# Causal attention inside a one-core language-model tower: the masks move from TensorE to VectorE and GpSimd, ScalarE rounds the steps below the diagonal

## The chip, the cores and the metric

One Trainium2 chip, one of its cores. The metric is the device time of one execution in microseconds (us); less is better. PE is TensorE, DVE VectorE, ACT ScalarE, POOL GpSimd, SP SyncE.

## What is computed

The program is a whole tower: token and position embeddings, four layers of a state-space mixer, a causal attention with a low-rank key/value projection, and a routed feed-forward layer of eight experts. Tokens: 2 sequences of 2048, width 256. The change is in the attention, whose reference is

```python
latent_kv = x @ w_kv_down                       # 256 -> 128
kv = latent_kv @ w_kv_up
k, v = (kv[..., :HD], kv[..., HD:])             # 16 heads of 64
q = (x @ w_q).reshape(Bx, Tx, N_HEAD, HEAD_SIZE)
att = jnp.einsum('bqhd,bkhd->bhqk', q, k) * scale
causal = jnp.tril(jnp.ones((Tx, Tx), dtype=bool))
att = jnp.where(causal, att, -jnp.inf)
att = jax.nn.softmax(att, axis=-1)
y = jnp.einsum('bhqk,bkhd->bqhd', att, v)
return y.reshape(Bx, Tx, HD) @ w_out
```

## The kernel before

Five stages follow each other: `build_token_mixer` (0 to some 930 us), `build_latent` (to 977), `build_attention` (to 3107), `build_router`, `build_routed`. Each engine runs its own program in order, and the engines meet at semaphores alone. Most stages are loops (`Fori`) on every engine, whose bodies are unrolled rounds. Semaphores of a stage are given back at its end and not cleared.

**Jobs.** Attention has 8 pairs of heads, 2 sequences, 2 heads a pair: 32 jobs of one head and one sequence. A loop body holds four jobs (`hh` = 0 to 3) and runs seven times; one job stands ahead of the loop and four behind it. While job g runs, the projections, splits and row maxima of job g + 1 are woven into its steps (`weave`): even `hh` projects values ("v", at steps 13, 15, 17, 19), odd `hh` projects queries and keys ("proj", at steps 0 to 10).

**Steps.** Scores are held transposed, keys on the partitions: a step is one key block of 128 by one query block of 512. With 4 query blocks there are 40 steps, of which 16 (indices 0 to 3, 8 to 11, 20 to 23, 36 to 39) are on the diagonal and compute 512, 384, 256 or 128 columns; the other 24 are full. In loop s every engine handles `scores` of step s + 4 (`LAG`), and PE also `values` of step s:

- PE `scores`: two products of fp32r halves into `ps_s` (ring of two), and on the diagonal a third, L1270, which adds `mask_kq` (-1e30 above the diagonal) through the identity.
- ACT: `e = exp(ps_s)`, L1169.
- POOL: `e_hi` = `e` rounded to fp32r, L1081.
- DVE: `e_lo = e - e_hi`, L1246, four steps of five; POOL does the fifth, L1070.
- PE `values`: v_hi e_hi, v_hi e_lo, v_lo e_hi into `ps_o`, L1281 to L1283. It waits for `e_lo` ahead of all three.

**Maxima.** The softmax subtracts an approximate row maximum. For each of 40 tiles of 128 queries by up to 512 keys, PE computes the product once more, L1343, with queries on the partitions, into `ps_max` (ring of three); on the 16 diagonal ones L1346 adds `mask_qk`. DVE reduces each (L1227) into `part_max`, and per block of 512 queries `max_end` reduces again (L1233) and writes the negative twice (L1239). PE turns it to a row (L1357), ACT copies it into `q_hm` (L1160), where it is an extra row of the contraction, so the scores come out with the maximum subtracted.

**Splits** of q and k of the next job, in four pieces c: ACT L1154 to L1156 round, DVE L1212 and L1215 subtract, POOL L1093 copies. They come at steps 2, 5, 8, 11 of odd jobs and 0, 2, 4, 6 of even ones. The first maximum of a block waits for them.

The order on each engine is that of the code: on ACT a step's splits stand ahead of its exponential, on DVE ahead of its maxima and its `e_lo`, on POOL the split of step s + 3 ahead of the rounding of step s + 4.

Of the kernel before, what the change touches and what calls it, by code (L numbers as in the profile page):

```python
# [5 lines left out]
P = 128  # L6
# [31 lines left out]
def build_token_mixer(nc, d, h_out):  # L38
# [37 lines left out]
    with ExitStack() as ctx:  # L76
# [3 lines left out]
        def sem(name):  # L80
            return ctx.enter_context(nc.semaphore(name))
# [584 lines left out]
def build_latent(nc, d, rows_in, x_t, c_t):  # L666
# [7 lines left out]
    with ExitStack() as ctx:  # L674
# [46 lines left out]
        def _(pool):  # L721
# [6 lines left out]
            with pool.Fori(0, GROUPS // PAR) as rnd:  # L728
# [7 lines left out]
        def _(dve):  # L736
# [23 lines left out]
            with dve.Fori(0, GROUPS // PAR) as rnd:  # L760
                for i in range(PAR):
                    row_stats(rnd * PAR + i, i, (rnd + 1) * 16)
                    if i % 2 == 1:
                        normalise(rnd * PAR + i - 1, i - 1)
                        normalise(rnd * PAR + i, i)

        @block.tensor
        def _(pe):
# [4 lines left out]
            with pe.Fori(0, GROUPS // PAR) as rnd:  # L773
# [21 lines left out]
        def _(act):  # L795
            act.sem_inc(x_ready.sem, x_ready.start)
            act.sem_inc(c_ready.sem, c_ready.start)
            with act.Fori(0, GROUPS // PAR) as rnd:
# [14 lines left out]
def build_attention(nc, d, x_t, c_t, o_t, sums):  # L813
# [35 lines left out]
    S_RING, E_RING, O_RING, MAX_RING = 2, 5, 2, 3  # L849
    assert NS % E_RING == 0 and NS % S_RING == 0 and NQB % O_RING == 0 and LAG < E_RING  # L850

    with ExitStack() as ctx:
# [30 lines left out]
        row_max = sb("at_row_max", [P, NQT])  # L883
# [52 lines left out]

        def split_done(g, s):

            turn, slot = divmod(s, E_RING)
            if slot == E_RING - 1:  # L940
                return e_split_pool.sem, e_split_pool.done(g, turn + 1)
            return e_split_dve.sem, e_split_dve.done(g, (E_RING - 1) * turn + slot + 1)
# [43 lines left out]
        def run(eng, job):  # L986
# [6 lines left out]
            with eng.Fori(0, PAIRS - 1) as rnd:  # L993
# [7 lines left out]
        def _(sp):  # L1001
# [21 lines left out]
            with sp.Fori(0, PAIRS - 1) as rnd:  # L1023
# [15 lines left out]
        def _(pool):  # L1039
            start(pool, [q_hi2, e_rounded, e_split_pool, v_rounded])  # L1040
            pool.memset(ident_f[:], 0.0).then_inc(zeroed, 1)
            pool.memset(ident_b[:], 0.0).then_inc(zeroed, 1)
            pool.memset(mask_qk[:], 0.0).then_inc(zeroed, 1)
            pool.memset(mask_kq[:], 0.0).then_inc(zeroed, 1)
            pool.memset(zeros[:], 0.0).then_inc(zeroed, 1)
            pool.wait_ge(zeroed, 5)
            for m in (ident_f, ident_b):
                pool.affine_select(out=m[:], in_=m[:], compare_op=ALU.not_equal, fill=1.0, base=0,
                                   pattern=[[-1, P]], channel_multiplier=1).then_inc(masks_set, 1)

            pool.affine_select(out=mask_qk[:], in_=mask_qk[:], compare_op=ALU.is_ge, fill=MASKED, base=0,
                               pattern=[[-1, P]], channel_multiplier=1).then_inc(masks_set, 1)
            pool.affine_select(out=mask_kq[:], in_=mask_kq[:], compare_op=ALU.is_ge, fill=MASKED, base=0,
                               pattern=[[1, P]], channel_multiplier=-1).then_inc(masks_set, 1)
            pool.memset(part_max[:], LOWEST).then_inc(masks_set, 1)

            def job(g, hh, rnd, more, runs):
# [5 lines left out]
                for s in range(NS):  # L1063
                    on, sn = ahead(s, LAG - 1)
                    if (more if on else runs) and sn % E_RING == E_RING - 1:
                        qb, kc = STEPS[sn]
                        off = max(0, kc - KPQ * qb) * P
                        pool.wait_ge(e_rounded.sem, e_rounded.done(g + on, sn + 1))
# [5 lines left out]
                    if (more if on else runs):  # L1074
# [33 lines left out]
        def _(act):  # L1108
            start(act, [proj_drained, v_drained, turned_drained, q_hi, k_hi, k_dup, e_ready, o_copied])
            act.wait_ge(masks_set, 5)  # L1110
            act.wait_ge(zeroed, 5)
# [11 lines left out]
            def job(g, hh, rnd, more, runs):  # L1123
# [7 lines left out]
                for s in range(NS):  # L1131
# [31 lines left out]
                    if (more if on else runs):  # L1163
# [6 lines left out]
                                       scale=SCALE).then_inc(e_ready.sem, 1)  # L1170
                    if runs and s in ENDS:
# [9 lines left out]
        def _(dve):  # L1181
            start(dve, [los, max_read, max_step, e_split_dve, v_split])

            dve.wait_ge(zeroed, 5)
# [14 lines left out]
            def job(g, hh, rnd, more, runs):  # L1199
# [6 lines left out]
                for s in range(NS):  # L1206
                    for what, n, c in todo[s]:
# [15 lines left out]
                        elif what == "max":  # L1223
# [3 lines left out]
                            dve.tensor_reduce(part_max[:, i, u:u + 1], ps_max[n % MAX_RING][:, 0:w], AX.X,  # L1227
                                              ALU.max).then_inc(max_read.sem, 1)
                        elif what == "max_end":
# [3 lines left out]
                            dve.tensor_reduce(row_max[:, ts], part_max[:, ts, :], AX.X,  # L1233
                                              ALU.max).then_inc(max_step.sem, 1)
                            dve.wait_ge(max_step.sem, max_step.done(g + 1, 3 * c + 1))

                            dve.wait_ge(turned.sem, turned.done(g, c + 1))
                            for col in (0, HD):
                                dve.tensor_scalar(minus_max[:, ts, col], row_max[:, ts], -1.0, None,  # L1239
                                                  ALU.mult).then_inc(max_step.sem, 1)  # L1240
                    on, sn = ahead(s, LAG - 1)
                    if (more if on else runs) and sn % E_RING < E_RING - 1:
                        qb, kc = STEPS[sn]
                        off = max(0, kc - KPQ * qb) * P
                        dve.wait_ge(e_rounded.sem, e_rounded.done(g + on, sn + 1))
# [7 lines left out]
        def _(pe):  # L1253
            start(pe, [proj_full, v_full, turned, max_full, s_full, pv_done])
            def scores(g, s, h):
# [11 lines left out]
                diagonal = kc >= KPQ * qb  # L1267
                mm = pe.matmul(out[:, off:], k_lo[h][:, keys], q_hm[h][:, queries], start=False, stop=not diagonal)  # L1268
                if diagonal:
                    mm = pe.matmul(out[:, off:off + P], ident_b[:], mask_kq[:], start=False, stop=True)  # L1270
                mm.then_inc(s_full.sem, 1)

            def values(g, s, h, b):
# [1044 lines left out]
```

## Time and profile before

| | us |
|---|---|
| median of 3 runs | 3585.61 (3583.16 to 3590.05) |
| the profiled execution, its own time | 3585.78 |
| its span, first to last instruction | 3583.7 |
| attention, first to last matmul | 981 to 3107 |

Shares of the span: PE 89% busy, DVE 79%, POOL 53%, ACT 47%. Matmuls overlap each other in the records (a 512-column fp32r one is shown as 0.39 us, and the next starts 0.23 us later), so PE's rate is read from starts. The idle time in brackets is that of the engine just before the instruction, and behind the arrow stands what released it. "issue" is time in which nothing shown was waited for.

### The profile page before, as it was taken

The page shows a single profiled execution, that of the slowest core. Times are in us where ns is not written, and L with a number is a line of the kernel's source. Part 1 is how long each engine was busy: PE and PEld are TensorE (multiplying, and loading weights), DVE is VectorE, ACT ScalarE, POOL GpSimd, SP SyncE. Part 2 cuts the span into 40 slices and gives each one's busy share as a digit, 9 for nine tenths or more (in the row PEclk, how much of TensorE's full clock was granted, in tenths as well). Part 3 has the DMA queues.
Part 4 walks back from the last instruction along what each step waited for, and adds up shares of the span by engine and source line. Part 5 has one row for each costly group of instructions (what it writes and reads, how often), then busy time and mean ns, then how long its engine had stood idle before and what let it go on. Part 6 is the DMA issues. An engine that isn't in the chain of part 4 may idle for free. (4 is left out here: it accounts for less than half of the span.)

```text
span 3583.7 us, 59464 instructions
## 1 busy us (share of the span) xinstructions
PE 3184.6 (89%) x15286; PEld 2239.2 (62%) x15286; DVE 2817.8 (79%) x5066; ACT 1671.0 (47%) x3047; POOL 1883.7 (53%) x2365
## 2 busy tenths in 40 slices
PE   6999899989589989999999999999999999788387
PEld 4666666666356666666666666666666666466276
DVE  6988888988587887887887788788778888655654
ACT  4444444444245545545545545545545555300154
POOL 3545545454345666665666565666656656600154
PEclk9999999999789999999999999999999999899599
DMA  3000000000100000000000000000000000243144
GB/s 118 24 7 24 1 19 12 7 7 1 63 4 12 10 10 12 10 10 13 9 10 13 9 10 13 10 9 14 9 10 13 9 10 10 79 148 108 55 111 100
DMA packets 70845, 100.52 MB, mean 28 GB/s; under 512 B 16224, under 2 KB 48224, under 8 KB 70240
## 3 DMA queue, kind: packets, MB, share of 16 engines
q1 hardware_dynamic: 52320, 74.24, 6.9%
q0 software_dynamic: 7680, 12.72, 1.8%
q10 hardware_dynamic: 10496, 9.51, 0.8%
q8 instruction: 145, 2.38, 0.3%
q14 instruction: 204, 1.67, 0.1%
HBM read 62.50 MB, written 33.95 MB: 27 GB/s over the span
## 5 line engine op out<-in xcount | busy, mean ns | idle before, releaser
L1081 POOL TENSOR_SCALAR at_e_hi<-at_e 128x512 fp32r<-128x512 f32 (+3 forms) x1280 | 829.1, 654 | 716.2 <-ACT at_e L1169 563.1
L1169 ACT ACTIVATE at_e<-at_ps_s 128x512 f32<-128x512 f32 (+3 forms) x1280 | 673.6, 531 | 639.0 <-PE at_ps_s L1268 316.0
L1227 DVE TENSOR_REDUCE at_part_max<-at_ps_max 128x1 f32<-128x512 f32 (+3 forms) x1280 | 754.7, 603 | 158.3 <-PE at_ps_max L1346 84.1
L1246 DVE TENSOR_TENSOR at_e_lo<-at_e,at_e_hi 128x512 fp32r<-128x512 f32 (+3 forms) x1024 | 724.1, 713 | 45.0 <-POOL at_e_hi L1081 39.9
L1343 PE MATMUL at_ps_max<-at_k_hh,at_q_hl 128*128 128x512 f32 (+3 forms) x1280 | 538.2, 435 | 68.0 <-DVE at_part_max L1227 47.4
L1281 PE MATMUL at_ps_o<-at_e_hi,at_v_hi 128*66 128x512 f32 (+3 forms) x1280 | 499.6, 390 | 15.7 <-DVE at_e_lo L1246 14.1
L1266 PE MATMUL at_ps_s<-at_q_hl,at_k_hh 128*128 128x512 f32 (+3 forms) x1280 | 479.4, 375 | 25.3 <-issue 20.4
L1268 PE MATMUL at_ps_s<-at_q_hm,at_k_lo 128*128 128x512 f32 (+3 forms) x1280 | 473.8, 370 | 0.0
L1283 PE MATMUL at_ps_o<-at_e_hi,at_v_lo 128*66 128x512 f32 (+3 forms) x1280 | 467.1, 365 | 0.0
L1282 PE MATMUL at_ps_o<-at_e_lo,at_v_hi 128*66 128x512 f32 (+3 forms) x1280 | 466.8, 365 | 0.0
L1070 POOL TENSOR_TENSOR at_e_lo<-at_e,at_e_hi 128x512 fp32r<-128x512 f32 (+2 forms) x256 | 333.6, 1303 | 47.2 <-POOL at_e_hi L1081 38.2
L430 DVE SCALAR_TENSOR_TENSOR tm_u<-tm_xin,tm_conv_w,tm_u 128x512 f32<-128x512 f32 x384 | 318.7, 851 | 44.2 <-ACT tm_xin L331 35.0
L1343 PEld LDWEIGHTS at_ps_max<-at_k_hh,at_q_hl 128*128 128x128 f32 x1280 | 250.7, 197 | 160.3 <-DVE at_part_max L1227 73.3
L1266 PEld LDWEIGHTS at_ps_s<-at_q_hl,at_k_hh 128*128 128x128 f32 x1280 | 246.0, 192 | 129.7 <-issue 24.8
L1268 PEld LDWEIGHTS at_ps_s<-at_q_hm,at_k_lo 128*128 128x128 f32 x1280 | 245.5, 192 | 39.6
L579 PE MATMUL tm_ring_a<-tm_x_hi,tm_w_in_hi 128*128 128x512 f32 x512 | 221.5, 433 | 45.3 <-DVE tm_x_lo L492 26.0
L611 PE MATMUL tm_ring_d<-tm_w_out,tm_u 128*128 128x256 f32 x1024 | 231.9, 383 | 6.8 <-POOL tm_u L309 6.6
L1283 PEld LDWEIGHTS at_ps_o<-at_e_hi,at_v_lo 128*66 128x66 f32 x1280 | 177.9, 139 | 92.8 <-issue 4.1
L1282 PEld LDWEIGHTS at_ps_o<-at_e_lo,at_v_hi 128*66 128x66 f32 x1280 | 180.2, 141 | 72.9 <-issue 11.1
L1281 PEld LDWEIGHTS at_ps_o<-at_e_hi,at_v_hi 128*66 128x66 f32 x1280 | 184.7, 144 | 57.7 <-DVE at_e_lo L1246 30.7
L611 PEld LDWEIGHTS tm_ring_d<-tm_w_out,tm_u 128*128 128x128 f32 x1024 | 195.3, 192 | 39.0 <-POOL tm_u L309 8.1
L284 POOL TENSOR_TENSOR tm_rstd<-tm_var_eps,tm_minus_half 128x4 f32<-128x4 f32 x32 | 33.6, 1051 | 336.7 <-DVE tm_var_eps L469 336.7
(252 smaller groups left out, 5769.5 us busy)
## 6 DMA issues: line engine op xcount, KB each, us to landing
attention_t<-at_o_sb SPq DMA_DIRECT2D x128, 128.0 KB
ro_o_slab<-attention_t SPq DMA_DIRECT2D x8, 2048.0 KB, 10.9
ex_w_up<-in_w_up SPq DMA_DIRECT2D x8, 768.0 KB, 4.1
ex_w_dn<-in_w_dn SPq DMA_DIRECT2D x8, 768.0 KB, 5.9
tm_done<-in_w_in SPq DMA_DIRECT2D x8, 512.0 KB, 4.9
h_mixed<-tm_done SPq DMA_DIRECT2D x8, 512.0 KB, 2.8
la_rows<-h_mixed SPq DMA_DIRECT2D x8, 512.0 KB, 4.5
ro_rows<-h_mixed SPq DMA_DIRECT2D x8, 512.0 KB, 5.2
```

The source lines that it names most:

```text
L611: mm = pe.matmul(ring_d[n % D_RING][:, j, :], y[:, c, t * P:(t + 1) * P], w_out[:, l, c, :], start=(c == 0), stop=(c == IC - 1))
L1070: pool.tensor_tensor(e_lo[sn % E_RING][:, off:], e[sn % E_RING][:, off:], e_hi[sn % E_RING][:, off:].bitcast(F32), ALU.subtract).then_inc( ...
L1081: pool.tensor_scalar(e_hi[sn % E_RING][:, off:], e[sn % E_RING][:, off:], 1.0, 1.0, ALU.mult, ALU.mult).then_inc(e_rounded.sem, 1)
L1169: act.activation(e[sn % E_RING][:, off:], ps_s[sn % S_RING][:, off:], ACT.Exp, scale=SCALE).then_inc(e_ready.sem, 1)
L1227: dve.tensor_reduce(part_max[:, i, u:u + 1], ps_max[n % MAX_RING][:, 0:w], AX.X, ALU.max).then_inc(max_read.sem, 1)
L1246: dve.tensor_tensor(e_lo[sn % E_RING][:, off:], e[sn % E_RING][:, off:], e_hi[sn % E_RING][:, off:].bitcast(F32), ALU.subtract).then_inc(e ...
L1266: pe.matmul(out[:, off:], k_hh[h][:, keys], q_hl[h][:, queries], start=True, stop=False)
L1268: mm = pe.matmul(out[:, off:], k_lo[h][:, keys], q_hm[h][:, queries], start=False, stop=not diagonal)
L1281: pe.matmul(out[:, off:], v_hi[b][:, kc, h, :], e_hi[i][:, off:], start=(kc == 0), stop=False)
L1282: pe.matmul(out[:, off:], v_hi[b][:, kc, h, :], e_lo[i][:, off:], start=False, stop=False)
L1283: pe.matmul(out[:, off:], v_lo[b][:, kc, h, :], e_hi[i][:, off:], start=False, stop=(s in ENDS)).then_inc(pv_done.sem, 1)
L1343: mm = pe.matmul(out[:, 0:w], q_hl[hn][:, i * P:(i + 1) * P], k_hh[hn][:, u * QB:u * QB + w], start=True, stop=not diagonal)
```

## The change

1. The two masks through PE go. The diagonal maxima become one DVE operation that adds a mask in bf16 (now 512 columns wide, its last 128 holding the triangle) while it takes the maximum, and writes the sum back to PSUM. On the diagonal steps POOL sets the upper triangle of `e` to zero (128x128 `affine_select`) ahead of its rounding, in place.
2. On the 24 steps below the diagonal ACT computes the exponential a second time, straight into `e_hi` with its rounding, and POOL makes `e_lo`. On the 16 diagonal ones POOL rounds and DVE makes `e_lo`. A score buffer is free after the second exponential where there are two.
3. `values` takes its two e_hi products first and waits for `e_lo` ahead of the third alone.
4. `max_end` is one operation: a negated reduce into the one column that the next job uses.
5. Every `Fori` gets `hint_back_edge=True`, a branch hint at the top of each iteration for the branch that closes it.
6. The router's POOL program first clears the 44 semaphores of the token mixer.

```diff
+    DIAGONAL = [kc >= KPQ * qb for qb, kc in STEPS]
+    BELOW = [s for s in range(NS) if not DIAGONAL[s]]
+    ACT_ROUNDS = BELOW
+    POOL_SPLITS = ACT_ROUNDS
...
-            with eng.Fori(0, PAIRS - 1) as rnd:
+            with nc.Fori(0, PAIRS - 1, engines=(eng.engine,), hint_back_edge=True) as rnd:
...
 POOL
-                    if (more if on else runs) and sn % E_RING == E_RING - 1:
+                    if (more if on else runs) and sn in POOL_SPLITS:
...
+                        pool.wait_ge(e_ready.sem, e_ready.done(g + on, sn + 1))
+                        pool.wait_ge(pv_done.sem, pv_done.done(g + on, sn + 1 - E_RING))
+                        pool.wait_ge(*rounded(g + on, sn))
                         pool.tensor_tensor(e_lo[sn % E_RING][:, off:], e[sn % E_RING][:, off:], ...
...
-                    if (more if on else runs):
+                    if (more if on else runs) and sn not in ACT_ROUNDS:
...
+                        if DIAGONAL[sn]:
+                            block_e = e[sn % E_RING][:, off:off + P]
+                            pool.affine_select(out=block_e, in_=block_e, compare_op=ALU.is_ge, fill=0.0, base=0,
+                                               pattern=[[1, P]], channel_multiplier=-1).then_inc(e_masked.sem, 1)
+                            pool.wait_ge(e_masked.sem, e_masked.done(g + on, so_far(sn, ON_DIAGONAL)))
                         pool.tensor_scalar(e_hi[sn % E_RING][:, off:], e[sn % E_RING][:, off:], 1.0, 1.0, ...
...
 ACT
                         act.activation(e[sn % E_RING][:, off:], ps_s[sn % S_RING][:, off:], ACT.Exp,
                                        scale=SCALE).then_inc(e_ready.sem, 1)
+                        if sn in ACT_ROUNDS:
+                            act.wait_ge(pv_done.sem, pv_done.done(g + on, sn + 1 - E_RING))
+                            act.activation(e_hi[sn % E_RING][:, off:], ps_s[sn % S_RING][:, off:], ACT.Exp,
+                                           scale=SCALE).then_inc(e_rounded_act.sem, 1)
...
 DVE
+                            if u == i // KPQ:
+                                found = ps_max[n % MAX_RING][:, 0:w]
+                                dve.tensor_tensor_reduce(
+                                    out=found, in0=found, in1=mask_qk[:, QB - w:], scale=1.0, scalar=LOWEST, op0=ALU.add, op1=ALU.max,
+                                    accum_out=part_max[:, i, u:u + 1]).then_inc(max_read.sem, 1)
+                            else:
...
-                            dve.tensor_reduce(row_max[:, ts], part_max[:, ts, :], AX.X,
-                                              ALU.max).then_inc(max_step.sem, 1)
...
-                            for col in (0, HD):
-                                dve.tensor_scalar(minus_max[:, ts, col], row_max[:, ts], -1.0, None,
-                                                  ALU.mult).then_inc(max_step.sem, 1)
+                            dve.tensor_reduce(minus_max[:, ts, (1 - hn) * HD], part_max[:, ts, :], AX.X, ALU.max,
+                                              negate=True).then_inc(max_step.sem, 1)
...
-                    if (more if on else runs) and sn % E_RING < E_RING - 1:
+                    if (more if on else runs) and sn not in POOL_SPLITS:
...
 PE
-                pe.wait_ge(e_ready.sem, e_ready.done(g, s + 1 - S_RING))
+                pe.wait_ge(*scores_free(g, s - S_RING))
...
-                if diagonal:
-                    mm = pe.matmul(out[:, off:off + P], ident_b[:], mask_kq[:], start=False, stop=True)
...
+                pe.wait_ge(*rounded(g, s))
+                pe.matmul(out[:, off:], v_lo[b][:, kc, h, :], e_hi[i][:, off:], start=(kc == 0), stop=False)
+                pe.matmul(out[:, off:], v_hi[b][:, kc, h, :], e_hi[i][:, off:], start=False, stop=False)
                 pe.wait_ge(*split_done(g, s))
...
-                            if diagonal:
-                                mm = pe.matmul(out[:, w - P:w], ident_b[:], mask_qk[:], start=False, stop=True)
...
 router, POOL
+            for s in over:
+                pool.sem_clear(s)
```

## Rows read from the trace of the kernel before

**Rows 1.** Busy time by stretch: PE, PEld, DVE, ACT, POOL, then clock, DMA share, GB/s.
```profile
1697.00:1702.00 5.00, 4.80 (x28) 2.92 (x27) 4.84 (x9) 4.69 (x9) 3.25 (x5) 1.00 0.12 27
...
3066.38:3106.50 40.12, 39.48 (x200) 26.83 (x198) 25.39 (x29) 20.66 (x40) 37.36 (x45) 1.00 0.06 14
2000.00:3000.00 1000.00, 945.35 (x4801) 636.51 (x4800) 811.74 (x1427) 529.07 (x1002) 611.38 (x820) 0.98 0.04 10
```

**Rows 2.** Timeline of one loop below the diagonal (start, duration, engine, line).
```profile
1736.75 1.85 POOL L1070 TENSOR_TENSOR at_e_lo<-at_e,at_e_hi 128x512 fp32r<-128x512 f32 x1 [0.18 <-POOL at_e_hi L1081]
1737.23 0.39 PE L1266 MATMUL at_ps_s<-at_q_hl,at_k_hh 128*128 128x512 f32 x1
...
1738.62 0.40 PE L1266 MATMUL at_ps_s<-at_q_hl,at_k_hh 128*128 128x512 f32 x1
```

**Rows 3.** Groups by line and shape, 1050 to 3000: busy us, mean ns, idle before.
```profile
L1227 DVE TENSOR_REDUCE at_part_max<-at_ps_max 128x1 f32<-128x512 f32 x832 | 561.2, 682 | 90.2 <-PE at_ps_max L1343 60.8 <-PE at_ps_max L1346 23.0
L1246 DVE TENSOR_TENSOR at_e_lo<-at_e,at_e_hi 128x512 fp32r<-128x512 f32 x655 | 533.1, 814 | 20.9 <-POOL at_e_hi L1081 18.8
L1169 ACT ACTIVATE at_e<-at_ps_s 128x512 f32<-128x512 f32 x832 | 492.0, 595 | 396.2 <-PE at_ps_s L1268 286.0 <-PE at_ps_s L1270 73.7 <-DVE at_e_lo L1246 34.0
...
L1070 POOL TENSOR_TENSOR at_e_lo<-at_e,at_e_hi 128x512 fp32r<-128x512 f32 x179 | 262.4, 1466 | 31.4 <-POOL at_e_hi L1081 27.5 <-POOL at_q_hm L1093 3.9
...
L1310 PE MATMUL at_ps_m<-x_t,at_w_q 128*128 128x512 f32 x240 | 115.0, 602 | 2.2 <-issue 1.4
```

**Rows 4.** Branches of attention's loop: least, median, longest ns, first and last start.
```profile
L993 PEldq COMPARE_BRANCH  x7: 76/3342/3636, 1290.0 to 2875.4; - x7
```

**Rows 5.** Timeline of PE with both masks, 384-column step.
```profile
1287.89 0.33 PE L1268 MATMUL at_ps_s<-at_q_hm,at_k_lo 128*128 128x384 f32 x1
...
1288.07 0.23 PE L1270 MATMUL at_ps_s<-at_mask_kq,at_ident_b 128*128 128x128 bf16 x1
...
1288.11 0.48 PE L1343 MATMUL at_ps_max<-at_k_hh,at_q_hl 128*128 128x512 f32 x1
...
1288.43 0.23 PE L1346 MATMUL at_ps_max<-at_mask_qk,at_ident_b 128*128 128x128 bf16 x1
...
1288.47 0.37 PE L1281 MATMUL at_ps_o<-at_e_hi,at_v_hi 128*66 128x384 f32 x1
```

**Rows 6.** Waits from 1050 to 3000: us in total, times, longest.
```profile
PEld at_ps_max L1343 <- DVE at_part_max L1227: 62.1, 78, 1.7
...
PEld at_ps_o L1281 <- DVE at_e_lo L1246: 25.3, 54, 1.3
```

**Rows 7.** Start of an even job: the stretch by engine, then its timeline.
```profile
1690.10:1697.00 6.90, 5.00 (x21) 3.64 (x19) 5.28 (x9) 5.54 (x10) 3.56 (x5) 0.75 0.19 50
...
1692.26 1.05 ACT L1169 ACTIVATE at_e<-at_ps_s 128x512 f32<-128x512 f32 x2
...
1692.88 0.32 PE L1343 MATMUL at_ps_max<-at_k_hh,at_q_hl 128*128 128x128 f32 x1 [1.90 <-DVE at_k_lo L1215]
...
1694.40 0.63 PE L1266 MATMUL at_ps_s<-at_q_hl,at_k_hh 128*128 128x512 f32 x1
...
1694.97 1.40 POOL L1070 TENSOR_TENSOR at_e_lo<-at_e,at_e_hi 128x512 fp32r<-128x512 f32 x1 [0.28 <-POOL at_q_hm L1093]
...
1695.27 1.66 DVE L1215 TENSOR_TENSOR at_k_lo<-at_k_raw,at_k_hh 64x512 fp32r<-64x512 f32 x1
```

**Rows 8.** Single lines nearest to the new operations: least, median, longest ns.
```profile
L430 DVE SCALAR_TENSOR_TENSOR tm_u<-tm_xin,tm_conv_w,tm_u x384: 737/752/1750, 26.0 to 899.2; 128x512 f32<-128x512 f32 x192
...
L726 POOL TENSOR_SCALAR_AFFINE_SELECT la_ident<-la_ident x1: 292/292/292, 939.9 to 939.9; 128x128 f32<-128x128 f32 x1
...
L1048 POOL TENSOR_SCALAR_AFFINE_SELECT at_ident_f<-at_ident_f x1: 459/459/459, 979.6 to 979.6; 128x128 f32<-128x128 f32 x1
```

**Rows 9.** Timeline: a POOL split and DVE's v_lo side by side.
```profile
1728.30 1.29 POOL L1070 TENSOR_TENSOR at_e_lo<-at_e,at_e_hi 128x512 fp32r<-128x512 f32 x1
1728.37 1.77 DVE L1220 TENSOR_TENSOR at_v_lo<-at_v_raw,at_v_hi 128x512 fp32r<-128x512 f32 x1 [0.52 <-POOL at_v_hi L1102]
```

**Rows 10.** POOL's semaphore increments in the mixer; then the router's start.
```profile
L255 POOLq EVENT_SEMAPHORE  x4: 17/17/17, 0.8 to 1.0; - x4
...
3114.83 1.15 ACT L1721 ACTIVATE ro_spread<-ro_spread_f 128x512 fp32r<-128x512 f32 x2 [7.52 <-POOL ro_spread_f L1505]
3115.03 2.25 DVE L1626 TENSOR_SCALAR cc_dist_mod<-cc_dist 128x128 int32<-128x128 int32 x1 [9.27 <-POOL cc_cand_bits L1514]
```

More of the change, by code:

```diff
@@ L772, in _ @@
             pe.wait_ge(w_down_in, 16)
[L773 removed]
+            with nc.Fori(0, GROUPS // PAR, engines=(pe.engine,), hint_back_edge=True) as rnd:
                 for i in range(PAR):
@@ L935, in build_attention, with so_far, rounded, scores_free @@
         block = ctx.enter_context(nc.Block())
+        def so_far(s, chosen):
+            jobs, within = divmod(s, NS)
+            return jobs * len(chosen) + sum(1 for x in chosen if x <= within)
         def split_done(g, s):
[L939 to L942, printed above, removed]
+            if s % NS in POOL_SPLITS:
+                return e_split_pool.sem, e_split_pool.done(g, so_far(s, POOL_SPLITS))
+            return e_split_dve.sem, e_split_dve.done(g, s + 1 - so_far(s, POOL_SPLITS))
+        def rounded(g, s):
+            if s % NS in ACT_ROUNDS:
+                return e_rounded_act.sem, e_rounded_act.done(g, so_far(s, ACT_ROUNDS))
+            return e_rounded_pool.sem, e_rounded_pool.done(g, s + 1 - so_far(s, ACT_ROUNDS))
+        def scores_free(g, s):
+            if s % NS in ACT_ROUNDS:
+                return rounded(g, s)
+            return e_ready.sem, e_ready.done(g, s + 1)
         def projects_values(hh, rnd, runs):
@@ L1022, in _ @@
             load_v(0)
-            with sp.Fori(0, PAIRS - 1) as rnd:
+            with nc.Fori(0, PAIRS - 1, engines=(sp.engine,), hint_back_edge=True) as rnd:
                 for hh in range(HEADS_PER_ROUND):
@@ L1262, in scores @@
                     pe.wait_ge(q_hi2.sem, q_hi2.done(g, qb + 1))
-                pe.wait_ge(e_ready.sem, e_ready.done(g, s + 1 - S_RING))
+                pe.wait_ge(*scores_free(g, s - S_RING))
                 out = ps_s[s % S_RING]
                 pe.matmul(out[:, off:], k_hh[h][:, keys], q_hl[h][:, queries], start=True, stop=False)
-                diagonal = kc >= KPQ * qb
-                mm = pe.matmul(out[:, off:], k_lo[h][:, keys], q_hm[h][:, queries], start=False, stop=not diagonal)
-                if diagonal:
-                    mm = pe.matmul(out[:, off:off + P], ident_b[:], mask_kq[:], start=False, stop=True)
-                mm.then_inc(s_full.sem, 1)
+                pe.matmul(out[:, off:], k_lo[h][:, keys], q_hm[h][:, queries], start=False,
+                          stop=True).then_inc(s_full.sem, 1)
             def values(g, s, h, b):
@@ L1900, in run @@
         def run(eng, step):
-            with eng.Fori(0, E // 2 - 1) as rnd:
+            with nc.Fori(0, E // 2 - 1, engines=(eng.engine,), hint_back_edge=True) as rnd:
                 for i in range(2):
@@ L1970, in _ @@
             gather(1, 1)
-            with pool.Fori(0, E // 2 - 1) as rnd:
+            with nc.Fori(0, E // 2 - 1, engines=(pool.engine,), hint_back_edge=True) as rnd:
                 for i in range(2):
```

103 lines of the change are left out of this document (49 added, 54 removed).

## The prediction

> **What bounds the kernel now.** I read the page first, then the stretches by engine, the timeline of single loops, and the waits. The page has TensorE (PE) busy 89% of the span, and attention is 60% of it. Inside attention PE is busy 94.5%, VectorE (DVE) 81%, GpSimd (POOL) 61%, ScalarE (ACT) 53% [rows 1]. Busy time says little on PE, whose matmuls overlap, so I count starts. A clean loop below the diagonal starts six 512-column matmuls in 1.39 us (1737.23 to 1738.62), 0.232 us each [rows 2]; a narrower one costs by its columns, 0.174 at 384. A job (one head of one sequence) has 40 steps. With no stall and no mask it would cost: 24 steps x 6 x 0.232 = 33.4 us; the diagonal steps and tiles, four each of 512, 384, 256 and 128 columns (0.232 + 0.174 + 0.116 + 0.058 = 0.58), 6 x 4 x 0.58 = 13.9; query projections 115.0 us over 29.5 jobs = 3.9 [rows 3], keys half of that and values as keys, 7.8 in busy time, 7 without its overlap; the turns of the maxima, 16 of 128 columns, 0.9. Together 55.3. Six loop bodies of four jobs lie between the first and the last branch, 1290.0 to 2875.4, so a job takes 66.1 us [rows 4]. PE loses 10.8 a job: more the change can't win there.
>
> Where it goes, per job. (a) Masks: L1268 to L1270 to L1343 takes 0.18 + 0.04 where 0.174 is due, L1343 to L1346 to L1281 0.32 + 0.04 where 0.232 is [rows 2, 5]. A pair costs 0.17, sixteen pairs 2.8; with the weight loads squeezed around them 3.1. (b) The taken branch that closes the loop holds PE 3.34 us in the median, the one not taken 0.076 [rows 4]: 0.8. (c) Waits on DVE in mid-job: maximum buffer 62.1 and e_lo 25.3 over 29.5 jobs [rows 6]: 3.0. (d) The rest, 3.9: smaller waits, above all the start of even jobs, where PE idles 1.90 us for k_lo and then runs at its lower level (granted clock 0.75 over 1690.1 to 1697.0; a 512-column matmul takes 0.63 us instead of 0.40) [rows 7, 2]. So DVE's queue is the second bound: L1227 and L1246 at 682 and 814 ns apiece [rows 3].
>
> **The change, part by part**, per job.
>
> PE: 32 mask matmuls go. About a quarter lie where PE waits anyway, so of 3.1 I take 2.4. `values` puts its two e_hi products ahead of the one that needs e_lo, so that wait starts 0.46 later.
>
> DVE: 19 of its full splits (24 x 4/5) go, 19 x 0.81 = -15.5; some 3 narrow ones come from POOL, +1.5. Eight small operations on four columns go; I leave them out, their waits are part of (d). Sixteen maxima become a masked reduce with its sum written back, an operation that no row shows. Below, it costs the reduce itself, 682 ns at 512 columns, no change. Above, it is a reduce and a two-input pass (L430, 752 ns [rows 8]): +0.45 over the widths, +7. I take +1, nearest to one pass. DVE goes from 54 to 41 us, 47 at worst. Cover is gone if it is 47 and the extra falls where the ring of three maximum buffers is full: then (c) stays.
>
> ACT: 24 second exponentials of 595 ns, of which back to back 0.46 is a slot (two in 1.05) [rows 3, 7]: +11, from 35 to 46. Behind them on its queue wait L1154 to L1156, and for those DVE's splits, PE's maxima and POOL's q_hm. In 1697 to 1702 ACT is busy 4.69 of 5.00 us [rows 1]. The four doubled steps at a job's start come just before that stretch, where ACT idles; I take half of 4 x 0.46 as new delay in every second job: +0.5. A score buffer is held for two exponentials, some 1.1 of the 2.8 us (two loops) until its next use: hidden.
>
> POOL: before, 40 roundings and 8 splits; after, 16 roundings, 16 selects, 24 full splits. The split takes 1466 ns in the mean [rows 3] and 1.29 at its best beside DVE [rows 9]; with fewer DVE splits I take 1.33: 32. Diagonal roundings 16 x 0.5 = 8. A 128x128 select takes 292 ns alone, 459 beside DVE [rows 8]; with the wait for its end 0.5: 8. q_hm and v's share 4. Sum 52 of some 61 us, 85%: not the bound, but next in line. In the twelve steps in a row below the diagonal PE needs 1.39 each and POOL 1.33: it keeps up. In the last job, 40.12 us with POOL busy 37.36 [rows 1], it is level with PE: no gain there.
>
> Of (c) and (d), 6.9, the waits in mid-job go, 3.0 less what the masked reduce and POOL's locks leave: I take 2.7. The chain at a job's start (L1154, L1212, L1215, first maximum) stays, and the lower clock behind it, since none of its links is changed [rows 7].
>
> Hints: in attention ACT and DVE catch up while PE is held, so of 3.34 I take 2.9, six times, and 3 for the mixer's one. No row shows a hint; bounds 0 and 7 x 3.34 = 23. I take 20.
>
> The router: POOL clears 44 semaphores first. Four increments start within 0.2 us [rows 10], so 0.07 each, 3 us; nothing hides them, since ACT (L1721) and DVE (L1626) wait for POOL's patterns there [rows 10], and the reciprocal for PE stands behind in DVE's queue. +3. At attention's start two selects of 0.46 fewer [rows 8]: -1.
>
> Sum: 31 jobs x (2.4 + 2.7 - 0.5) = 143; hints 20; -2: **161 us**. Own time 3585.8 (span 3583.7), median of the runs 3585.6: **3425 us**. A measurement can tell about 0.2% from no change.
>
> **Rivals.**
> 1 (forecast, 0.53): as above, 3370 to 3480.
> 2. Nearly all stalls go, as they come from DVE's queue: 31 x (3.1 + 6) + 20 = 302, 3284; half of (d) kept, 3330. For: DVE falls from 54 to 41. Against: the chain at a job's start. 0.13.
> 3. ACT and POOL pace the loop. POOL's splits cost 1.47 as now, select and rounding with contention 1.2 a step: 35 + 19 + 4 = 58 us, and the start chain slips the full 4 x 0.46 and more. A job takes 63 to 64: 31 x 2.3 + 15 = 86, **3500**. For: ACT at 94% in 1697 to 1702. 0.20.
> 4. Slower: POOL and DVE lock each other out. L1215 begins 0.3 us after a POOL split of 1.40 us and takes 1.66; v_lo takes 1.77 beside one of 1.29 [rows 7, 9]; DVE's own least is near 0.68. Splits on POOL would hold 31 of 66 us instead of 12, and each of the 26 two-operand DVE operations (16 e_lo, 8 q and k, 2 v) would lose up to one split, POOL's stretch to the longest seen, 1.85 [rows 2]. POOL then needs 24 x 1.85 + 19 + 4 = 67 us a job, past today's 66: 31 x 1 - 18 = +13, **3600**. It decides from 1.8 us a split on. Against: DVE runs fewer two-operand instructions than now, and maxima beside splits keep their 682 ns. 0.09.
> The Trainium skill, page "SBUF — State Buffer", section "SBUF: two separate sides", says that of a DVE operation with two SBUF inputs and a GpSimd operation the one that starts first holds the shared port pair for the whole instruction and the other fully blocks; by that rule, with which the 1.66 and 1.77 agree, tripling POOL's splits leads towards rival 4, while splits that cost 1.29 give the sum above.
> 5. Gains and delays cancel within 0.2%: 0.05.
>
> **Numbers.** 3330 to 3540 reaches over half of rival 2 and nearly all of rival 3, and leaves out 0.06 below and 0.14 above. The forecast's own range is 3370 to 3480. Faster 0.86, same 0.05, slower 0.09.
>
> **What the profile after would show.** A job of some 61 us; PE's branch under 0.5 us; in attention DVE near 68% busy, ACT 76%, POOL 85%; PE's waits on at_part_max under a third of 62; the idle ahead of a job's first maximum still near 1.9 us, with the dip of the clock behind it; POOL's split near 1.33. I am wrong if the masked maximum takes over 0.9 us at 512 columns, if POOL's split stays at 1.47 or above, or if PE waits for second exponentials by more than 1 us a job.

## The result, and the profile after

The kernel after takes **3541.16 us** in the median of four runs (3534.18 to 3545.98), the kernel before 3584.72 beside it: ratio 0.9874, interval 0.9852 to 0.9897. That is 43 us faster where 161 were forecast, and 1 us outside the range. The profiled execution took 3534.18 us, its span is 3532.4. Attention's first to last matmul went from 2125.8 to 2072.8 us. In the profiles of all versions the first matmul of attention stands near 980 or near 988 us (978.5 to 988.5), whatever was changed in attention, so the experiments below are read by their medians and by the length of attention.

Page of after, busy time by engine:

```profile
PE 3090.9 (88%) x14262; PEld 2211.7 (63%) x14262; DVE 2481.5 (70%) x4810; ACT 2029.4 (57%) x3815; POOL 2161.6 (61%) x2617
```

Busy time by stretch of after, to set beside the last row of [rows 1] (same columns):

```profile
2000.00:3000.00 1000.00, 922.78 (x4425) 641.89 (x4424) 674.94 (x1348) 720.12 (x1408) 770.08 (x966) 0.99 0.04 10
```

The branches of attention's loop, to set beside [rows 4]:

```profile
L1015 PEldq BRANCH_PREFETCH_HINT  x7: 31/36/36, 1025.6 to 2561.5; - x7
...
L1015 PEldq COMPARE_BRANCH  x7: 80/350/368, 1281.2 to 2817.1; - x7
```

Groups of after by line and shape from 1050 to 2950, to set beside [rows 3]:

```profile
L1089 POOL TENSOR_TENSOR at_e_lo<-at_e,at_e_hi 128x512 fp32r<-128x512 f32 x713 | 921.6, 1311 | 234.4 <-ACT at_e_hi L1199 207.8 <-PE at_ps_o L1315 10.1 <-ACT at_e L1195 6.4
...
L1199 ACT ACTIVATE at_e_hi<-at_ps_s 128x512 fp32r<-128x512 f32 x711 | 422.6, 594 | 0.0
...
L1261 DVE CUSTOM_DVE_ANT_0 at_ps_max<-at_ps_max,at_mask_qk 128x512 f32<-128x512 f32 x118 | 81.5, 691 | 23.8 <-PE at_ps_max L1373 23.8
L1251 DVE TENSOR_TENSOR at_v_lo<-at_v_raw,at_v_hi 128x512 fp32r<-128x512 f32 x60 | 74.8, 1247 | 84.9 <-POOL at_v_hi L1128 84.9
...
L1261 DVE DVE_READ_ACCUMULATOR2_ANT at_part_max<- 128x1 f32 x471 | 65.0, 138 | 0.3
```

Waits of after in the same stretch, to set beside [rows 6]:

```profile
PEld at_ps_s L1300 <- ACT at_e_hi L1199: 62.6, 83, 1.6
...
PE at_ps_s L1300 <- ACT at_e_hi L1199: 41.9, 59, 1.2
PEld at_ps_max L1373 <- DVE at_part_max L1265: 39.2, 49, 1.9
PE at_ps_max L1373 <- DVE at_k_lo L1246: 38.1, 29, 2.4
...
PEld at_ps_o L1315 <- DVE at_e_lo L1280: 5.1, 28, 0.2
```

What the reader is to see: every operation that was added came out at its forecast price. The branch is at 0.35 us, the masked maximum at 0.69 us (and 0.14 for reading its accumulator), POOL's split at 1.31. Yet PE is idle more, 923 of 1000 us busy where it was 945: its work shrank, and the time did not shrink with it. The wait on e_lo is gone (25.1 to 5.1 in this same stretch), that on the maxima fell by a third only (60.6 to 39.2), and a new one stands on top: PE waits for ACT's second exponential.

Where in a job this lies can be counted from the starts of each step's last value matmul, L1283 and L1315: the distance between two of them, less what the matmuls between them cost unhindered. Means over six loop bodies, us:

| | before | after |
|---|---|---|
| job 0, 1, 2, 3 of a loop body | 68.3, 65.3, 65.4, 65.3 | 64.9, 64.0, 62.9, 64.1 |
| of it unhindered: even job, odd job | 53.5, 60.2 | 52.2, 58.9 |
| stall, job 0, step 0 (the taken branch) | 4.06 | 0.86 |
| even jobs (2), step 7 | 2.44 | 0.10 |
| even jobs (2), step 4 | 0.32 | 1.47 |
| even jobs (2), steps 23 and 24 | 2.2 | 3.5 |
| odd jobs (3), step 3 | 0.46 | 1.75 |
| odd jobs (3), step 13 | 0.49 | 1.40 |
| odd jobs (3), step 18 | 0.91 | 0 |
| last job | 41.3 | 44.8 |

Old stalls vanished and new ones of like size came at other steps. The largest one in after, from the timeline (step 23 of job 0 of a body):

```profile
1830.43 3.02 POOL L1089 TENSOR_TENSOR at_e_lo<-at_e,at_e_hi 128x512 fp32r<-128x512 f32 x2
...
1831.27 1.04 DVE L1280 TENSOR_TENSOR at_e_lo<-at_e,at_e_hi 128x256 fp32r<-128x256 f32 x1
...
1832.23 1.77 DVE L1251 TENSOR_TENSOR at_v_lo<-at_v_raw,at_v_hi 128x512 fp32r<-128x512 f32 x1
...
1834.66 0.19 PEld L1373 LDWEIGHTS at_ps_max<-at_k_hh,at_q_hl 128*128 128x128 f32 x1 [1.91 <-DVE at_part_max L1265]
```

and the stretches behind it:

```profile
1834.00:1837.00 3.00, 1.45 (x7) 0.80 (x7) 2.87 (x8) 1.22 (x3) 2.42 (x2) 0.98 0.00 0
1837.00:1840.00 3.00, 3.00 (x10) 2.22 (x11) 1.16 (x2) 1.54 (x3) 0.57 (x1) 0.50 0.19 44
```

Two splits on POOL (3.02 us) lie over two subtractions on DVE. The one of 256 columns takes 1.04 us (0.41 in f2_dve, the version without splits on POOL, below), v_lo 1.77 (0.68 there). A maximum stands behind both in DVE's queue, PE's weight load stands idle 1.91 us for it, and then the granted clock is 0.50, the lower level of 1.2 GHz, for three microseconds.

The router starts later, as forecast; beside [rows 10], ACT's wait there grew from 7.52 to 10.38 us:

```profile
3062.32 1.15 ACT L1750 ACTIVATE ro_spread<-ro_spread_f 128x512 fp32r<-128x512 f32 x2 [10.38 <-POOL ro_spread_f L1534]
```

### The profile page after: what moved, and what is told of

Same layout as the page of the kernel before. It is cut to its first block and busy times, and to the rows that moved or that the text cites. A ratio compares the mean times of both kernels' runs of the same rounds, so it can differ in the third digit from the quotient of the medians.

```text
span 3532.4 us, 59827 instructions
## 1 busy us (share of the span) xinstructions
PE 3090.9 (88%) x14262; PEld 2211.7 (63%) x14262; DVE 2481.5 (70%) x4810; ACT 2029.4 (57%) x3815; POOL 2161.6 (61%) x2617
## 3 DMA queue, kind: packets, MB, share of 16 engines
q14 instruction: 212, 1.74, 0.2%
## 5 line engine op out<-in xcount | busy, mean ns | idle before, releaser
L1089 POOL TENSOR_TENSOR at_e_lo<-at_e,at_e_hi 128x512 fp32r<-128x512 f32 x768 | 991.3, 1311 | 239.4 <-ACT at_e_hi L1199 210.8
L1265 DVE TENSOR_REDUCE at_part_max<-at_ps_max 128x1 f32<-128x512 f32 x768 | 522.5, 686 | 242.2 <-PE at_ps_max L1373 240.6
L1373 PE MATMUL at_ps_max<-at_k_hh,at_q_hl 128*128 128x512 f32 (+3 forms) x1280 | 501.4, 408 | 73.3 <-DVE at_k_lo L1246 45.5
L1315 PE MATMUL at_ps_o<-at_e_lo,at_v_hi 128*66 128x512 f32 (+3 forms) x1280 | 464.8, 363 | 5.3 <-DVE at_e_lo L1280 2.0
L1313 PE MATMUL at_ps_o<-at_e_hi,at_v_hi 128*66 128x512 f32 (+3 forms) x1280 | 461.6, 361 | 0.0
L1199 ACT ACTIVATE at_e_hi<-at_ps_s 128x512 fp32r<-128x512 f32 x768 | 456.2, 594 | 0.0
L1280 DVE TENSOR_TENSOR at_e_lo<-at_e,at_e_hi 128x512 fp32r<-128x512 f32 (+3 forms) x512 | 295.6, 579 | 93.7 <-POOL at_e_hi L1106 91.5
L1373 PEld LDWEIGHTS at_ps_max<-at_k_hh,at_q_hl 128*128 128x128 f32 x1280 | 240.6, 191 | 179.3 <-issue 84.4
L431 DVE SCALAR_TENSOR_TENSOR tm_u<-tm_xin,tm_conv_w,tm_u 128x512 f32<-128x512 f32 x384 | 320.3, 854 | 44.8 <-ACT tm_xin L332 35.6
L1106 POOL TENSOR_SCALAR at_e_hi<-at_e 128x512 fp32r<-128x512 f32 (+3 forms) x512 | 289.8, 566 | 99.9 <-POOL at_e L1102 99.3
L1261 DVE CUSTOM_DVE_ANT_0 at_ps_max<-at_ps_max,at_mask_qk 128x128 f32<-128x128 f32 (+3 forms) x512 | 252.8, 494 | 138.9 <-PE at_ps_max L1373 137.5
L1315 PEld LDWEIGHTS at_ps_o<-at_e_lo,at_v_hi 128*66 128x66 f32 x1280 | 175.1, 137 | 106.3 <-DVE at_e_lo L1280 10.5
L1313 PEld LDWEIGHTS at_ps_o<-at_e_hi,at_v_hi 128*66 128x66 f32 x1280 | 175.4, 137 | 91.8 <-issue 10.4
```

The source lines that it names most:

```text
L431: dve.scalar_tensor_tensor(out=acc, in0=xin[:, c, j:j + BLK], scalar=conv_w[:, l, c, j:j + 1], in1=acc, op0=ALU.mult, op1=ALU.add).then_in ...
L1089: pool.tensor_tensor(e_lo[sn % E_RING][:, off:], e[sn % E_RING][:, off:], e_hi[sn % E_RING][:, off:].bitcast(F32), ALU.subtract).then_inc( ...
L1199: act.activation(e_hi[sn % E_RING][:, off:], ps_s[sn % S_RING][:, off:], ACT.Exp, scale=SCALE).then_inc(e_rounded_act.sem, 1)
L1280: dve.tensor_tensor(e_lo[sn % E_RING][:, off:], e[sn % E_RING][:, off:], e_hi[sn % E_RING][:, off:].bitcast(F32), ALU.subtract).then_inc(e ...
L1373: pe.matmul(ps_max[n % MAX_RING][:, 0:w], q_hl[hn][:, i * P:(i + 1) * P], k_hh[hn][:, u * QB:u * QB + w], start=True, stop=True).then_inc( ...
```

## The experiments

Two theories for the 118 us that are missing. **P**: POOL's splits took it, by what stands late behind them in POOL's queue, and by the lock: a DVE instruction with two SBUF operands takes longer beside one of them. (Theory B of the expectations is the lock alone.) **A**: ACT's second exponentials took it, by the new wait above. Beside them the question of what masks and hints were worth. Ratios are to the kernel before, timed on the same chip in the same job.

**a1_hints.** The kernel before with the hints alone.

```diff
-            with eng.Fori(0, PAIRS - 1) as rnd:
+            with nc.Fori(0, PAIRS - 1, engines=(eng.engine,), hint_back_edge=True) as rnd:
```

> The kernel before with the branch hints alone. Theory A (ScalarE's queue: the second exponentials stand ahead of the splits and hold the score buffers) and theory B (the port: GpSimd's 24 full splits a job block VectorE's two-operand operations) say the same here: the seven taken branches of TensorE fall from 3.34 to about 0.35 us, 3585 becomes 3566 (18 to 20 us off). A third view, C, that other engines' lateness takes the place of the branch, gives under 10 us off.

3578.74 us, 0.9976 (0.9967 to 0.9985): 8 us, not 20, as the third view of the expectation had it. The branch fell from 3.34 to 0.35 us all the same, and attention (PE) from 2125.8 to 2115.5. Job 0 of a loop body, which holds the branch, fell from 68.3 to 65.8 us, and job 2 rose from 65.4 to 65.9: part of the gain was waited away two jobs later.

**a2_masks.** After, with the roundings and splits where they were before. It has the hints and the masks off PE, and with them the small parts 3, 4 and 6 of the change.

```diff
-    ACT_ROUNDS = BELOW
-    POOL_SPLITS = ACT_ROUNDS
+    ACT_ROUNDS = []
+    POOL_SPLITS = [s for s in range(NS) if s % E_RING == E_RING - 1]
```

> The change with ACT_ROUNDS empty and VectorE and GpSimd sharing the splits four to one as before: masks off TensorE, hints, order of the products, but GpSimd rounds all 40 steps and ScalarE does nothing twice. Theory A: the second exponentials are what ate the gain, so this is faster than the change, 3500 to 3525. Theory B: GpSimd has only 8 splits, VectorE is not blocked, also faster than the change, about 3510. Theory D (masks were worth little, the gain of the change comes from VectorE's relief): slower than the change, 3550 to 3566.

3541.63 us, 0.9874 (0.9859 to 0.9889), attention 2076.5, in none of the ranges that were given. This is the time of the whole change: taking masks off PE, with the three small parts, gave 37 us beyond the hints, and moving the roundings to ACT and the splits to POOL gave nothing on top (4 us by attention).

**a3_act.** After, with ACT's rounding but the splits on DVE, 8 a job on POOL as before.

```diff
-    POOL_SPLITS = ACT_ROUNDS
+    POOL_SPLITS = [s for s in range(NS) if s % E_RING == E_RING - 1]
```

> The change with the splits shared four to one as before (VectorE 32, GpSimd 8) and ScalarE rounding the 24 steps below the diagonal. Theory A: ScalarE's load is that of the change, so no faster than 3541; with VectorE back at 32 splits rather 3545 to 3565. Theory B: GpSimd holds the port for 8 splits instead of 24, so faster than the change, 3490 to 3520.

3505.18 us, 0.9774 (0.976 to 0.9787), attention 2037.9, in the range of theory B. So the last two parts of the change are worth -36 (ACT rounds) and +36 (POOL splits). Waits of a2_masks from 1050 to 2950:

```profile
PEld at_ps_max L1373 <- DVE at_part_max L1265: 76.8, 82, 2.0
```

and of a3_act:

```profile
PEld at_ps_s L1300 <- ACT at_e_hi L1199: 60.0, 84, 1.6
...
PEld at_ps_max L1373 <- DVE at_part_max L1265: 32.9, 40, 1.9
```

ACT's rounding takes 44 us off the wait for maxima and puts 60 in as a wait for e_hi. DVE's wait for an e_hi of POOL's hardly changes (90.3 us in a2_masks, 83.9 in a3_act), so why the maxima come earlier stays open. The wait for e_hi is as long in a3_act (60.0) as in after (62.6): it is real, but not what tells these two apart.

**f2_dve.** After, with every split on DVE.

```diff
-    POOL_SPLITS = ACT_ROUNDS
+    POOL_SPLITS = []
```

> The kernel of a3_act with all 40 splits on VectorE, none on GpSimd. Theory B (every full split on GpSimd blocks VectorE's two-operand operations for up to 1.3 us): VectorE gains 8 splits of 0.7, but loses its blocks: 3490 to 3510, same as a3_act or faster. If VectorE's own load is the second bound: 3520 to 3545.

**3476.48 us** (3474.9 to 3478.8), 0.9696 (0.9683 to 0.971), attention 2011.4: 65 us below the change, below the 3490 to 3510 of theory B, and the best version found. Its row of the same stretch as [rows 1]:

```profile
2000.00:3000.00 1000.00, 934.41 (x4537) 657.89 (x4535) 842.43 (x1728) 730.70 (x1441) 308.74 (x613) 0.99 0.05 12
```

and its groups on DVE from 1050 to 2950:

```profile
L1280 DVE TENSOR_TENSOR at_e_lo<-at_e,at_e_hi 128x512 fp32r<-128x512 f32 x859 | 603.7, 703 | 40.9 <-ACT at_e_hi L1199 33.9 <-POOL at_e_hi L1106 4.7 <-issue 1.9
```

The same two subtractions (step 22 of an even job) in the timeline of f2_dve:

```profile
1934.96 0.41 DVE L1280 TENSOR_TENSOR at_e_lo<-at_e,at_e_hi 128x256 fp32r<-128x256 f32 x1
...
1935.30 0.68 DVE L1251 TENSOR_TENSOR at_v_lo<-at_v_raw,at_v_hi 128x512 fp32r<-128x512 f32 x1
```

DVE is busy 84%, more than before the change, and PE is served better than in after, where DVE is busy 67%: a split costs DVE 0.70 us here and 0.81 before [rows 3]. It is not that e_lo is ready sooner. Below the diagonal it is ready 2.55 us behind its e_hi in the mean here, for it queues on DVE, and 1.97 in after.

What is gone can be found by step. A loop body of after is 6.7 us longer than one of f2_dve (3.6, 0.6, 1.8 and 0.7 us by job). Of that, 3.3 and 1.7 us lie at steps 23 to 25 of the two even jobs, where the stall shown above stands: in all six bodies the two subtractions ahead of it take 1.04 and 1.77 us in after, 0.41 and 0.68 here. Another 0.6 and 0.7 lie at step 3 of the odd jobs, where PE waits for the first maximum, and there the lock is on DVE's half of a q split. In after and then in f2_dve:

```profile
1864.91 1.28 POOL L1089 TENSOR_TENSOR at_e_lo<-at_e,at_e_hi 128x512 fp32r<-128x512 f32 x1 [0.66 <-ACT at_e_hi L1199]
...
1865.42 1.31 DVE L1243 TENSOR_TENSOR at_q_hl<-at_q_raw,at_q_hl 64x512 fp32r<-64x512 f32 x1 [4.93 <-ACT at_q_hl L1180]
```
```profile
1841.42 0.68 DVE L1243 TENSOR_TENSOR at_q_hl<-at_q_raw,at_q_hl 64x512 fp32r<-64x512 f32 x1 [1.90 <-ACT at_q_hl L1180]
```

At step 11 of the even jobs 0.9 and 0.3 us are POOL's queue: PE waits there for an e_hi of POOL's in after and not here. The last job, after the loop, takes 44.8 us in after, with POOL busy 41.0 of them, and 40.3 here. P holds; that DVE's busy share had to fall does not.

**f1_relief.** a3_act, with five roundings near the starts of jobs given back to POOL.

```diff
+    ACT_ROUNDS = [s for s in BELOW if s not in (4, 6, 7, 12, 15)]
```

> The kernel of a3_act (splits shared four to one, 3505 us) with GpSimd rounding steps 4, 6, 7, 12 and 15 again: five second exponentials fewer a job, just where ScalarE also has a q/k split or has just had one. Theory A (ScalarE's queue holds up the score buffers behind the splits; TensorE's waits on the second exponential are 58.6 us from 1050 to 2900): 1.5 to 2 us a job less, 3450 to 3470. If the start chain is bound by VectorE and the port (theory B): 3500 to 3520.

3528.54 us, 0.9836 (0.9823 to 0.985): 23 slower than a3_act. PE's weight loads wait 24.4 us for e_hi instead of 60.0, but 56.8 for maxima instead of 32.9 and 26.5 for e_lo instead of 16.9. The time lies outside both ranges that were given. ACT is the better place for a rounding even where it makes PE wait, and so A does not explain why the last two parts gave nothing. The wait itself stays in every version with ACT's roundings (41.9 us of idle PE in after, 34.3 in f2_dve), and no run takes it away alone.

**f3_narrow.** f2_dve, with the four splits of 128 columns a job on POOL.

```diff
+    POOL_SPLITS = [s for s, (qb, kc) in enumerate(STEPS) if kc - KPQ * qb == KPQ - 1]
```

> The version with all 40 splits on VectorE, with only the four narrowest of a job (128 columns) given back to POOL. If every split on POOL costs by what stands behind it in POOL's queue, four short ones of some 0.4 us behind selects and roundings cost 5 to 15 us over 3476. If only the wide ones and the locks cost, or if VectorE's queue is what now paces the loop, no change or a gain of 5: 3470 to 3480.

3477.68 us, 0.9691 (0.9675 to 0.9707), the time of f2_dve, as expected if the wide ones alone do harm: where these four short splits run makes no difference that can be measured.

**d1_port, d2_queue, d3_short.** How does a split on POOL hurt: by standing in POOL's queue, or by the lock? a3_act with useless work on POOL at 18 places of each job, with its own wait for its end: one subtraction of two SBUF tiles, or three fills that read nothing.

```diff
+    for i in range(1):      # 3 in d2_queue and d3_short
...
+        pool.tensor_tensor(spare[:], c_t[:, 0:496], x_t[:, 0, 0:496], ALU.subtract) ...
+        # d2_queue: pool.memset(spare[:], 0.0)   d3_short: pool.memset(spare[:, 0:340], 0.0)
```

> The kernel of a3_act with 18 more two-operand operations a job on GpSimd, for nobody (two constant SBUF tiles subtracted into a spare one, 496 columns, about 1.3 us), at the places where the change had its full splits; GpSimd waits for each before it goes on. Theory B: they block VectorE as the real splits do, and VectorE has more two-operand work here, so at least the 36 us between a3_act and the change, 3541 to 3570. Theory E (what hurts is that e_lo comes late out of GpSimd, nothing else waits for these): 3505 to 3515.

> As d1_port, but three memsets of 496 columns in the place of each two-operand operation: GpSimd's queue is held as long, and no SBUF operand is read. Theory B (the blocking is of VectorE's reads): 3505 to 3515. Theory F (GpSimd's queue is what is late: its roundings, q_hm and v): as slow as d1_port.

> As the run with three fills of 496 columns at each of 18 places a job, with fills of 340 columns: POOL is held about 1.5 us a place, as long as by the one subtraction of 1.40 us, and by an operation that blocked no VectorE instruction. If a longer POOL queue is what costs and not the ports, the time is that of the subtractions' run, 3733, or above, 3700 to 3760. If the shared ports carry the price, it stays well under it, near the kernel without anything added (3505), at most 3600. Between the two the difference is the ports' share.

d1_port 3733.23 us, 1.0405 (1.0391 to 1.0419); d2_queue 3845.16, 1.0714 (1.0698 to 1.0731); d3_short 3630.69, 1.0117 (1.01 to 1.0134). All three lie outside what was expected of them: d1_port far above its 3541 to 3570, d2_queue above d1_port, d3_short between its two ranges. The fills of d2_queue held POOL about 2.07 us a place, longer than the subtraction did, so it could not tell the two apart. d3_short can. Timeline of POOL in d1_port:

```profile
2002.53 1.42 POOL L1099 TENSOR_TENSOR at_spare<-c_t,x_t 128x496 bf16<-128x496 f32 x1 [0.26 <-POOL at_spare L1099]
2004.20 1.41 POOL L1099 TENSOR_TENSOR at_spare<-c_t,x_t 128x496 bf16<-128x496 f32 x1 [0.25 <-ACT at_e_hi L1209]
```

and in d3_short:

```profile
2008.62 0.38 POOL L1099 MEMSET at_spare<- 128x340 bf16 x1 [0.27 <-ACT at_e_hi L1209]
...
2010.30 0.38 POOL L1099 MEMSET at_spare<- 128x340 bf16 x1 [0.23 <-POOL at_spare L1099]
```

One place takes 1.67 us in the one (2002.53 to 2004.20) and 1.68 in the other (2008.62 to 2010.30); the means over 1300 to 2700 are 1.66 and 1.68. DVE's groups from 1300 to 2700, d1_port and then d3_short:

```profile
L1290 DVE TENSOR_TENSOR at_e_lo<-at_e,at_e_hi 128x512 fp32r<-128x512 f32 x442 | 440.9, 997 | 59.1 <-POOL at_e_hi L1115 58.8
...
L1261 DVE TENSOR_TENSOR at_v_lo<-at_v_raw,at_v_hi 128x512 fp32r<-128x512 f32 x40 | 49.9, 1247 | 23.6 <-POOL at_v_hi L1137 23.6
```
```profile
L1290 DVE TENSOR_TENSOR at_e_lo<-at_e,at_e_hi 128x512 fp32r<-128x512 f32 x462 | 356.3, 771 | 85.3 <-POOL at_e_hi L1115 85.0
...
L1261 DVE TENSOR_TENSOR at_v_lo<-at_v_raw,at_v_hi 128x512 fp32r<-128x512 f32 x44 | 31.7, 721 | 65.4 <-POOL at_v_hi L1137 65.4
```

With the same hold, queue alone costs 3630.69 - 3505.18 = 126 us and queue with lock 228. So the lock is 102 of it, 45%, seen as 0.23 us on each e_lo and 0.53 on each v_lo. The rest is POOL's own results coming late: from 1300 to 2700, DVE's e_lo wait 140.4 us for an e_hi of POOL's in d3_short and 62.5 in a3_act. These shares are those of useless work laid on top of a3_act and need not be those of after, where, by the steps above, most of what f2_dve gets back stands behind DVE instructions that were locked out.

**b1_pe_masks.** After, with the 32 mask matmuls a job back on PE, adding zeros.

```diff
+    mm = pe.matmul(out[:, off:off + P], ident_b[:], mask_qk[:, 0:P], start=False, stop=True)
...
+    mm = pe.matmul(out[:, w - P:w], ident_b[:], mask_qk[:, 0:P], start=False, stop=True)
```

> The change with 32 matmuls a job of the masks' shape put back on TensorE at their old places (they add zeros, the result is the same). The price in the forecast, 2.4 us a job, makes it 74 us slower, 3615. If TensorE mostly waits for others where they stand, only their own start-to-start time counts, 1.3 us a job or less: 3541 plus 10 to 40.

3567.25 us, 0.9945 (0.9932 to 0.9959): 26 us over after, 0.8 a job, as the second theory had it. PE's idle time for maxima is 5.8 us from 1050 to 2950, where after has 21.2: part of the price of the matmuls was time that PE waits anyway.

**c1_nomask.** Before, with the mask matmuls taken out and nothing in their place, so it leaves the causal mask out.

```diff
-    diagonal = kc >= KPQ * qb          # and u == i // KPQ
+    diagonal = False
```

> The kernel before with its 32 mask matmuls a job taken out and nothing put in their place (the causal mask is left out of the maxima and of the scores, so this run prices the matmuls and computes something else). Forecast's theory: they cost 2.4 us a job on the path, 74 us, 3511. Theory after the masks' run on the changed kernel (put back, they cost 26 us): most of them lie where TensorE waits anyway, 0.8 to 1.2 a job, 25 to 37 us, 3548 to 3560.

3541.75 us, 0.9878 (0.9861 to 0.9896): 43 us, 1.4 a job, between the 2.4 of the one theory and the 0.8 to 1.2 of the other, nearer to the second. Its odd jobs fell from 65.3 to 63.1 us, by 2.2, near the forecast's 2.4; its even ones from 68.3 and 65.4 to 67.3 and 65.1 only. From 1050 to 2950 PE's weight loads wait longer than before (60.6 there) for maxima:

```profile
PEld at_ps_max L1343 <- DVE at_part_max L1227: 76.2, 91, 1.8
```

and at the start of an even job the clock is low for longer than in [rows 7]:

```profile
1680.00:1687.00 7.00, 6.46 (x29) 4.69 (x29) 5.67 (x10) 5.68 (x11) 5.46 (x7) 0.82 0.08 19
1687.00:1694.00 7.00, 4.58 (x14) 2.96 (x13) 6.81 (x10) 2.32 (x6) 4.46 (x7) 0.67 0.01 2
1694.00:1701.00 7.00, 7.00 (x34) 5.44 (x34) 6.42 (x13) 2.76 (x5) 4.31 (x5) 0.84 0.05 11
```

In 270 stretches of 7 us from 1050 on, the sum of 7 x (1 - granted clock) is 37 us before, 61 in c1_nomask, 32 in a2_masks, 10 in a3_act, 15 in after and in f2_dve. It bounds from above what the lower level cost. In c1_nomask PE, with less work of its own, waited longer for the same DVE (76.2 us against 60.6), and was at the lower level for longer (61 against 37).

## Why the prediction was wrong

The sign came out right, and so did the prices of the new operations; three terms of the sum were too large, and one step was wrong.

- **The step that failed** is "the waits in mid-job go, 3.0 less what the masked reduce and POOL's locks leave: I take 2.7", with what it rests on, "POOL 1.33: it keeps up" and "85%: not the bound". Masks and hints alone give the time of the whole change (a2_masks 3541.63, after 3541.16), so ACT's rounding and POOL's splits together gave 0, not 31 x (2.7 - 0.5) = 68. ACT's rounding gave 36; POOL's splits took 36 back, and 65 were to be had by taking all of them off POOL. The wait for maxima, said to fall under a third of 62, was 39.2. The forecast counted POOL's work, 52 us a job (770 of 1000 us, so 49 of 64, measured), and its rate in a row of steps, and left 0.3 us a job for locks and masked reduce together. What it missed is where the splits fall: over DVE subtractions with a maximum behind them that PE waits for (steps 23 to 25 of even jobs, step 3 of odd ones), and ahead of POOL's own e_hi (step 11). PE hardly waited for POOL's e_lo itself (1.8 us).
- **Rival 4's mechanism was at work inside the forecast.** A two-operand DVE instruction beside a split costs up to 1.1 us more (v_lo 1.25 us in the mean in after, 0.70 in f2_dve). Its price was wrong the other way: POOL's split did not stretch to 1.85 (1.31 in the mean, 1.74 at the longest), so the sum stayed below before. Rival 3 was nearest in its time (3500) and in its cause, ACT and POOL; a job took 63 to 65 us, near the 63 to 64 it gave, but POOL's operations were at the forecast's price and not at its own.
- **ACT, -0.5 a job**, was too small: the profile has PE idle 41.9 us for second exponentials over some 29.5 jobs, 1.4 a job, over the 1 us that was named as the sign. Only the net of ACT's rounding, a gain, was shown by a run.
- **Masks, 2.4 a job**, measured 1.2 (a2_masks less a1_hints, which holds the three small parts too), 1.4 (c1_nomask) and 0.8 (b1_pe_masks). "About a quarter lie where PE waits anyway" held in odd jobs (2.2) and failed in even ones (0.3 and 1.0), where PE then waited longer for DVE and ran longer at the lower clock.
- **Hints, 20**, measured 8. The branch did what was said. Of the 3.0 us that it lost, job 0 gained 2.6 and job 2 lost 0.6 again (a1_hints), 2.0 a body where 2.9 were taken. That DVE and ACT have less time to catch up is the likely reason, argued and not shown.
- **"The lower clock behind it" stays**: it did not. The granted clock was 1.00 over 1796 to 1801, behind that wait. The stall of 2.44 us at step 7 of even jobs went too, and seven of the nine dips that were left came once in four jobs, at step 24, behind the stall shown above. This was a gain of up to 22 us that the forecast left out.
- **A small slip**: POOL had 6 full splits a job (179 over 29.5 jobs [rows 3]), so 18 and not 19 left DVE, and 2 narrow ones came back, not 3; some 0.3 us a job of DVE's time, and nothing hangs on it.
- **Right**: the branch under 0.5 us; the masked maximum at one pass (0.69, and 0.14 beside it); POOL's split 1.31 for 1.33; DVE at 67.5% for 68; the router +3; the start chain's idle (1.63 us ahead of a job's first maximum at 1797.59, for 1.90). ACT at 72% for 76 and POOL at 77 for 85 are the same work in a longer job. The last job, "no gain", lost 3.5 us, and 4.0 in a2_masks, but gained 1.0 in f2_dve. The sum by runs: hints 8, masks 37, ACT 36, POOL -36 makes 45, and 43 was measured.

The Trainium skill, page "SBUF — State Buffer", section "SBUF: two separate sides", says that of a DVE operation with two SBUF inputs and a GpSimd one that reads SBUF the one that starts first holds the shared port pair for the whole instruction, and the other fully blocks. The 1.77 us of v_lo beside 3.02 us of splits agrees, and so does d3_short, whose fills read nothing and whose v_lo takes 0.72 us. d1_port against d3_short puts a price on it, 102 of 228 us.

## What to carry to other kernels

When work is moved to an engine with free time, price what stands behind it in that engine's queue and what it makes slower on other engines, and look at where it falls, not at the engine's busy share: the best version here has DVE busy 84% and POOL 31%, the change had 67% and 77%. Work taken off the bound engine is worth its full price only in stretches where nothing else is waited for; ask of each stretch what ends last once the work is gone. And build a change of several parts in a ladder: here the masks and hints alone were worth all of it, and one part undone was worth 65 us.

## What the runs showed of the hardware

A backward branch of PE's queue took 3.34 us without and 0.35 with a hint of 0.036 us at the loop's head. A fused add and maximum over 512 columns of PSUM takes 0.691 us, as long as the plain maximum (0.686), with a separate 0.138 us to read the accumulator. POOL's select on 128x128 takes 0.29 us alone and 0.32 in the mean beside others. POOL's two-operand subtraction of 512 columns takes 1.31 us where DVE's takes 0.70.
